# A second buffer for gathered rows, next weights split in two parts over two tiles, and weight loads ordered behind gathers

## The edit

The second chosen tile's own rows get a buffer of their own, `own2`, laid over the start of `X`, and their gather waits for the landing of the gather before instead of for TensorE's transposes of it. In the second tile TensorE's transposes of the first tile's own rows move behind the sums. The eight parts of the next W1 are made in two halves, in the second and the third tile. The load of the next W1 waits until the first own rows have landed; the three loads of `raw` wait for the landing of the second, the third and the last own rows. To unroll the third tile, every expert has at least three tiles (`LEAST`); here each has at least four.

```diff
-LEAST = 2
+LEAST = 3
+W1_PARTS = {1: range(0, KD), 2: range(KD, 2 * KD)}
+    own2 = at("own2", [P, D], F32, place[0])
@@ SyncE
             if e + 1 < GE:
+                s, _ = tiles_of(sp, e)
+                wait_first(sp, "ow_in", s * 16 + 16)
                 first_weights(e + 1)
                 row_bias(b1, e + 1, 0, "b1_in")
...
-            name, value = (("ag2_pe", last + 2), ("ow_in", last * 16 + 32), ("ag2_pe", made))[r]
+            name, value = (("ow_in", last * 16 + 32), ("ow_in", last * 16 + 48), ("ow_in", made * 16))[r]
@@ GpSimd
-        def own_rows(g, taken, stored=None):
-
-            wait_first(pool, "owt_pe", g + 1)
+        def own_rows(g, taken, stored=None, nth=0):
+
+            if nth == 1:
+                wait_first(pool, "ow_in", g * 16)
+            else:
+                wait_first(pool, "owt_pe", g + 1)
             take(1, g)
...
-                out=own[:, :], out_offset=None, in_=hidden,
+                out=(own2 if nth == 1 else own)[:, :], out_offset=None, in_=hidden,
...
+            own_rows(g, g * 3 + 2, nth=1)
+            next_counts(g, g * 3 + 3)
+            add_chosen(g - 1, g * 3 + 4)
@@ ScalarE and VectorE
-                if nth == 1:
-                    next_weights()
+                next_weights(nth)
...
-            def next_weights():
-                for k in range(K2 if e + 1 < GE else 0):
+            def next_weights(nth):
+                for k in W1_PARTS.get(nth, ()) if e + 1 < GE else ():
                     w1_low(e + 1, k)
@@ TensorE
                 if nth > 1:
-                    own_transposed(g - 1)
+                    own_transposed(g - 1, own2 if nth == 2 else own)
                     sum_transposed(g - 1)
...
                 if nth == 1:
                     sum_transposed(g - 1)
-                    own_transposed(g - 1)
                 sums(*range(NT - 3, NT - 1))
...
                 sums(NT - 1).then_inc(S["ag2_pe"], 1)
+                if nth == 1:
+                    own_transposed(g - 1)
                 if nth > 0:
                     summed_product(g - 1, e)
```

More of the change, by code:

```diff
@@ L701, in _ @@
             pool.reg_add(count, count, 1)
[L702 to L708, removed]
+            g = pool.snap(count, min_val=LEAST * e + 1, max_val=GTILES - LEAST * (GE - e) + 1)
+            own_rows(g, g * 3 + 2, nth=1)
+            next_counts(g, g * 3 + 3)
+            add_chosen(g - 1, g * 3 + 4)
+            pool.reg_add(count, count, 1)
+            with pool.Fori(2, n):
+                g = pool.snap(count, min_val=LEAST * e + 2, max_val=GTILES - LEAST * (GE - 1 - e) - 1)
+                own_rows(g, g * 3 + 2)
+                next_counts(g, g * 3 + 3)
+                add_chosen(g - 1, g * 3 + 4)
+                pool.reg_add(count, count, 1)
             g = tiles_before(pool, count, e + 1)
@@ L1881, in own_product, with own_transposed @@
             second_layer(owt, 0, True).then_inc(S["pr_pe"], 1)
-        def own_transposed(g):
+        def own_transposed(g, rows=own):
             pe.wait_ge(S["ow_in"], g * 16 + 16)
             for k in range(KD):
-                last = pe.transpose(B[4][:, cols(k)], own[:, cols(k)], ident[:, :])
+                last = pe.transpose(B[4][:, cols(k)], rows[:, cols(k)], ident[:, :])
             last.then_inc(S["owt_pe"], 1)
```

## The computation

```python
def sage_conv(h, W_l, b_l, W_r):
    aggr = jax.ops.segment_sum(h[src], dst, num_segments=n) * inv_deg
    return aggr @ W_l + b_l + h @ W_r
expert_outs = []
for e in range(NUM_EXPERTS):        # 4 experts, n = 1250 nodes, D = 512
    h = x
    for l in range(LAYERS):         # 2 layers
        h = sage_conv(h, Wl[e, l], bl[e, l], Wr[e, l])
        h = jax.nn.relu(h)
    expert_outs.append(h)
expert_outputs = jnp.stack(expert_outs, axis=1)
sel = jnp.take_along_axis(expert_outputs, top_i[:, :, None], axis=1)   # TOP_K = 2
out = jnp.sum(sel * top_v[:, :, None], axis=1)
```

## Baseline

| | before |
|---|---|
| median of 3 runs | 1292.64 us (1292.28 to 1292.91) |
| profiled execution, its time | 1297.76 us |
| its span | 1296.0 us |
| TensorE matmuls busy | 1204.6 us, 93% of the span |
| VectorE busy | 708.6 us, 55% |
| ScalarE busy | 401.9 us, 31% |
| GpSimd busy | 235.2 us, 18% |
| share of the chain that ended last | TensorE 70%, VectorE 10%, DMA 10%, issue 5% |

### Profiler output for the unedited kernel

The page is one execution under the profiler, slowest core; times in us unless marked ns, Lnnn a source line. Parts: engine busy times, 40 slices in busy tenths (PEclk is TensorE's granted clock), DMA queues, the critical chain, the costliest instruction groups (busy, mean ns, idle before and its releaser), DMA issues.

```text
span 1296.0 us, 19815 instructions
## 1 busy us (share of the span) xinstructions
PE 1204.6 (93%) x5684; PEld 938.7 (72%) x5685; DVE 708.6 (55%) x1935; ACT 401.9 (31%) x720; POOL 235.2 (18%) x286
## 2 busy tenths in 40 slices
PE   4999988999999999999999995999999999999994
PEld 3654454787777877887788874677878888888883
DVE  6788874656553455345434526484654455447552
ACT  3333314243431242134112312422432333235331
POOL 2000010006013013301430023026311111110111
PEclk9999998999999999999999988999999999999997
DMA  9600010293554444444544175038753355337522
GB/s 351 246 1 1 1 33 1 53 259 76 167 147 91 132 138 98 89 132 134 102 100 133 59 153 144 1 54 272 220 141 58 61 143 142 54 65 244 131 50 33
DMA packets 112871, 146.09 MB, mean 113 GB/s; under 512 B 54053, under 2 KB 54787, under 8 KB 112805
## 3 DMA queue, kind: packets, MB, share of 16 engines
q1 hardware_dynamic: 67732, 99.18, 24.0%
q0 software_dynamic: 16208, 38.89, 15.3%
q10 hardware_dynamic: 28864, 7.21, 3.1%
HBM read 79.62 MB, written 55.15 MB: 104 GB/s over the span
## 4 chain that ended last, share of the span: by engine, by line
PE 70%; DVE 10%; DMA 10%; issue 5%; ACT 2%; POOL 1%; DVEq 1%; SPq 0%; POOLq 0%; ACTq 0%
PE B L2014 21%; PE B L1862 16%; PE B L1660 11%; PE B L1869 7%; PE B L1802 6%; PE B L1950 3%; DMA xg<-slots 2%; DMA cols<-arow 2%; DMA arow<-counts,idxA 2%; PE B L1706 1%; PE B L1995 1%; DVE W1L L1307 1%; DMA out_rows<-y,y_tok 1%; PE B L2053 1%; DMA counts<-rows 1%
## 5 line engine op out<-in xcount | busy, mean ns | idle before, releaser
L2014 PE MATMUL B<-GUWH,xtH 128*128 (+1 forms) x344 | 139.0, 404 | 0.8 <-DVE xtL L1480 0.8
L2014 PE MATMUL B<-GUWH,xtL 128*128 (+1 forms) x344 | 134.6, 391 | 0.0
L749 POOL DMA_INDIRECT out_rows<-y,y_tok x44 | 68.8, 1564 | 360.6 <-ACT y L1002 351.0
L2014 PE MATMUL B<-GUWL,xtH 128*128 (+1 forms) x344 | 133.8, 389 | 0.0
L1802 PE MATMUL B<-GH,conv 128*128 128x512 f32 x210 | 85.1, 405 | 1.1 <-DVE conv L1390 1.1
L1153 DVE TENSOR_SCALAR key<-iota_key,keyT,neg_win 128x320 bf16<-128x320 int16 x240 | 85.1, 355 | 0.0
L1802 PE MATMUL B<-GL,conv 128*128 128x512 f32 x210 | 83.4, 397 | 0.0
L2014 PEld LDWEIGHTS B<-GUWH,xtL 128*128 128x128 f32 x344 | 64.5, 188 | 14.1
L2014 PE MATMUL B<-DNWH,htH 128*128 x176 | 73.1, 415 | 1.7 <-DVE htL L1480 1.7
L2014 PEld LDWEIGHTS B<-GUWH,xtH 128*128 128x128 f32 x344 | 64.7, 188 | 13.2 <-DVE xtL L1480 0.9
L2014 PEld LDWEIGHTS B<-GUWL,xtH 128*128 128x128 f32 x344 | 64.8, 188 | 11.9
(11 more groups left out here) (367 smaller groups left out, 2665.7 us busy)
## 6 DMA issues: line engine op xcount, KB each, us to landing
raw<-in_L_ffn_expert_gate_up SPq DMA_DIRECT2D x16, 1024.0 KB, 6.1
slots<-fill SPq DMA_DIRECT2D x5, 2112.0 KB, 19.8
hidden<-tr SPq DMA_DIRECT2D x40, 256.0 KB, 2.0
xg<-slots SPq DMA_DIRECT2D x34, 264.0 KB, 2.7
raw<-in_L_ffn_expert_down SPq DMA_DIRECT2D x8, 1024.0 KB, 5.8
W1R<-in_L_gnn_Wr SPq DMA_DIRECT2D x4, 1024.0 KB, 6.0
W1R<-in_L_gnn_Wl SPq DMA_DIRECT2D x4, 1024.0 KB, 9.0
W2R<-in_L_gnn_Wr SPq DMA_DIRECT2D x4, 1024.0 KB, 5.4
```

Of the source, the lines that this page charges most:

```text
L749: pool.indirect_dma_start(out=out, out_offset=bass.IndirectOffsetOnAxis(ap=y_tok[:, 0:1], axis=0), in_=y[:, :], in_offset=None, compute_op ...
L2014: last = pe.matmul(bank, rows[a][:, k, :], weights[b](k), start=k == 0 and n == 0, stop=k == KD - 1 and n == 2)
```

## Timing with the edit

Change in run time: +0.5%.

The changed kernel takes 1300.81 us (median of 9 runs, 1296.49 to 1302.87) against 1292.91 us for the kernel before (9 runs, 1290.18 to 1298.72). The ratio is 1.005, 95% interval 1.0031 to 1.0068: slower by 4.0 to 8.8 us.

A forecast was written before the change was run, and what follows sets the result against it. It took TensorE, about 10.9 us of work per chosen tile, to be held up twice per expert, by own-row gathers and agtL. 1292.6 less 5 (first three experts) less 7 (last expert) gave about 1280 us, range 1271 to 1288.

The forecast's parts named there:

- the cost of the late load: Chosen-tile stages: next weights' 2 MB leave some 7 us later, beside the columns, costing up to 2.9 us per expert.
- the split: Third tile's wait for agtL: half the W1L subtractions leave its chain, saving 2.4 us per expert, 7.3 us over three.
- the net: First three experts' chosen tiles: about 1.7 us per expert, 5 us in all, survives after the late load's cost.
- a way to the slower side: Weights slow columns, second gather and count rows 2 us more per expert than saved; last expert gains nothing; slower's chance 0.06.
- The clock: Product behind the agtL wait, 7.34 against 5.44 us: up to 1.9 us more back if the wait gets short enough.
- the shared loads: Last expert: loads behind gathers give back most of a 4.6 us wait and about 3 us of column delay, 7 us.

The follow-up runs named there:

- the one with the adds held: The changed kernel with scatter-adds held until the next columns land, except in each expert's first and last chosen tiles: 1334.65 us, ratio 1.0287.

## Looking back

### Why the prediction was wrong

**The main cause.** The next W1's load was made to wait until an expert's first own rows have landed, and that puts its 2 MB into the moment in which the gather of the third tile's count rows starts. That gather went from 4.98, 4.51 and 4.79 us to 8.22, 6.77 and 6.24 us in the first three experts. Everything of the third tile hangs on it: the columns, their conversion, and the next gather. Put alone into the kernel before, this wait costs 8.8 us (ratio 1.0068, 1.0043 to 1.0094); taken alone out of the changed kernel, it turns 1.0050 into 0.9969. The rest of the change is worth some 4 us (0.6 to 7.4 us), the wait costs some 9 us, and the sum, 5 us slower, agrees with the 4.0 to 8.8 us measured.

**Step that failed: the cost of the late load.** The forecast was 12 us faster, to about 1280 us. It had seen that the load would leave about 7 us later (it left 6.6 us later) and would run beside the columns. From one row, columns of 7.51 us beside a weight load, it took that this eats up to 2.9 us per expert, against 2.4 us that the split of the W1 work saves, and it settled on a net gain of 1.7 us per expert. It failed in two ways. The load met the count-row gather ahead of the columns: the load, released by the landing of the first own rows, and the gather start within 0.2 us of each other (372.43 and 372.58 us, and alike in the next two experts). And the net was chosen between two bounds of like size without a reason: the 8.8 us measured for the wait alone are 2.9 us per expert, the whole of the upper bound, and more than the split was to save. The forecast named a way to the slower side and gave it 1299 us, close to the 1300.81 us measured, with the weights slowing gathers and columns as its reason; it only took it to be unlikely. That the figure came so close is in part luck: that way also had the last expert gain nothing, which is not what the traces show.

**The clock, which the forecast had as a bonus only.** A product behind a wait had taken 7.34 us in place of 5.44 us, and the forecast hoped for up to 1.9 us per expert from it. In the changed kernel the slow stretch did not go; it moved to the sums of the third tile. Stretches of the changed kernel in its first expert (us, then busy time and number of instructions of PE, PEld, DVE, ACT, POOL; granted clock, DMA share, GB/s):

```profile
383.00:387.00 4.00, 2.03 (x7) 1.58 (x8) 1.67 (x6) 3.23 (x7) 0.09 (x1) 0.72 0.23 51
387.00:391.00 4.00, 4.00 (x11) 3.06 (x10) 3.77 (x8) 0.00 (x0) 1.71 (x3) 0.50 0.24 51
391.00:395.00 4.00, 4.00 (x18) 3.27 (x17) 0.66 (x2) 1.60 (x3) 2.84 (x3) 0.93 0.55 111
```

TensorE had waited 1.06, 0.68 and 1.84 us between 380 and 386 us, and then ran at 0.50 of its clock, which is the 1.2 GHz level: a sum's matmul took 0.63 us there and 0.39 to 0.40 us from 391.7 us on. The Trainium skill, "TensorE: Matmul & The Clock Gate", Part 1, says that the clock depends on how busy the engine has been; the rows agree. With the W1 load put back early in the changed kernel the slow stretches are gone. The first three experts' chosen tiles, first in the whole change, then with the load early (us, busy time and number of TensorE's matmuls, granted clock, DMA share, GB/s):

```profile
365.13:422.35 57.22, 53.18 (x234) 0.94 0.49 124
471.14:553.43 82.29, 75.33 (x338) 0.96 0.51 115
602.23:692.78 90.55, 83.95 (x390) 1.00 0.49 118
...
366.54:421.54 55.00, 50.43 (x234) 1.00 0.50 129
470.34:547.15 76.81, 72.74 (x338) 1.00 0.49 123
595.95:685.50 89.55, 83.70 (x390) 1.00 0.49 119
```

The whole change is 8.7 us longer here, and 5.6 us of that is the same matmuls taking longer; 3.1 us is idle time. These are one execution each. The mean granted clock of the timed runs says the same: 0.9799 in the nine of the whole change, 0.9846 in the ten with the load early. The difference of 0.0047 over 1295 us is about 6 us, an estimate that holds as far as TensorE sets the time. So the late load costs by the waits and, by the profiles more, by the clock that falls after them.

**Step that was mis-sized: the split.** Four W1 subtractions of 0.61 us were to leave the path ahead of agtL (the low part of the transposed sum, which TensorE needs for its product with W2), 7.3 us over three experts. They did: TensorE's waits for agtL in the first three experts fell from 9.0 to 2.6 us. But with the load late a wait for the converted columns, 6.2 us, came in their place, and with the load early agtL's waits were 5.9 us again, in six shorter ones. Alone in the kernel before the split gave 2.3 us (between 5.3 us faster and 0.8 us slower). In the changed kernel, with the load late, it cost about 6 us: without it the ratio was 1.0004 in place of 1.0050. So even without the late load the gain forecast was too large: the change then gave 4.0 us, not 12 us.

The traces show a loop that goes with it, not what it costs. Shorter work on VectorE can let the epilogue (bias, relu and weight of a finished tile) end sooner, so that the scatter-add of the finished rows and the own-row gather leave beside the column transfer; columns then take 4.5 to 6.2 us in place of 3.4 to 3.6 us, and the loop of count rows, columns, conversion and next count rows takes 11 to 13 us per tile against TensorE's 10.9 us. The split is not needed for it: in the kernel before with nothing changed but the waits of the three loads of `raw`, the second expert's add left at 506.43 us, the columns at 506.77 us and took 4.68 us, and gathers stood 11.3 to 11.7 us apart. With the load early in the changed kernel the slow loop was there too (12.1 to 12.5 us) and the kernel was still faster than before. So the loop by itself is not the cause. That it costs where the loop starts late, with no slack left, fits these runs; no run shows it by itself.

**Step that was right, but smaller in the times: the shared loads.** The last expert was to gain 7 us, from its own rows and columns no longer held back by the loads of `raw`. By the two profiles it gained 5.7 us (106.7 to 101.0 us from its first layer to the last product); the first columns fell from 7.51 to 3.56 us, and TensorE's longest wait for own rows, 4.6 us, is gone, but a new wait for agtL of 3.8 us stands close to its place. Alone in the kernel before, the later waits of these loads gave 2.6 us in the times (5.4 us to none). The forecast took its 7 us from a single profiled execution which was 5 us slower than the median.

**What stays open.** The size of the 8.8 us is known from the times and not from the path. In the profile of the kernel with the wait alone the first columns are converted 2.2 to 2.4 us later in each of three experts, but part of that is hidden: TensorE's idle time in these tiles is no longer than before (15.0 against 15.6 us), and its matmuls take 2.7 us longer. The three experts take 2.2 us longer there than in the profile of the kernel before and 5.5 us longer than in the profile of a kernel that is the same up to there; the scatter of single executions is as large as these differences. The mean granted clock of the timed runs, 0.9766 in seven with the wait alone and 0.9793 in 18 of the kernel before, would give about 3.5 us of the 8.8 us by the same estimate as above. The second buffer was not run alone; the split and the shared-load waits gave 2.3 and 2.6 us alone, and all but the load wait gave 4.0 us together. No gain of the buffer is seen, and with these intervals a small gain or loss is not excluded.

### What to carry to other kernels

A transfer that is held back to spare one gather lands on the next one: before moving a large load, list what starts in the microseconds behind its new release, and ask first of all which of those transfers begins a chain. A load that is not needed soon (here it was sent at 365.84 us and first used at 379.49 us in the kernel before) was better sent early, ahead of the chain's transfers, even though one gather that TensorE waits for took longer by it (6.64 us in the first expert, 3.34 us with the load behind it). Where a bound of a cost and a bound of a gain are nearly equal, the middle is no forecast: the order in which the two events fall decides, and it can be read from the starts in the trace. And a wait moved is not a wait saved: read the granted clock of a stretch beside its idle time, since here most of the profiled loss was in matmuls that ran slower.

### What the runs showed of the hardware

A gather of 128 count rows took 4.0 to 5.2 us when the weight load had left some 6 us earlier, and 6.2 to 9.3 us with 2 MB starting beside it. A column transfer took 3.4 to 3.6 us (the medians of the kernel before and of the one with the adds held), and 4.5 to 6.2 us in the second expert of the whole change, where the scatter-add had left 0.9 to 1.6 us ahead of it: about 1 us in the order of two issues went with a loop of 11 to 13 us per tile in place of 10.5 us. Executions of one and the same kernel before ran from 1289.29 to 1302.16 us, which is more than the change moves, and the time went with the granted clock: 0.981 to 0.986 in the five fastest of 25, 0.976 to 0.978 in the five slowest.
